# Start-up of a batch-split recommendation network: two weight tiles on ScalarE's queue, centring on ScalarE, zero matmuls between the steps

## The diff under test

The head goes out in two parts, the batch-norm columns first, and the input in four parts by block, all on SyncE's queue. Weight tile 0 goes out in two halves and weight tile 1 behind them on ScalarE's queue. ScalarE takes mean less x for each block (`centre`) and VectorE then does one operation per block (`normalize`) with a negated weight. Tile 0's weights are rounded and split by halves, and its matmuls go by halves. Eight zero matmuls at the start become six, and six more (one of 512 and five of 256 columns) are issued between the steps that make the scale and `diag` (`keep_busy`). GpSimd issues four of the eight transfers that fill the first shifted copy, between two weight tiles, and the number of weight tiles ahead becomes 4 + n // 12 instead of 3 + n // 4. Two clearings on GpSimd move to a later tile.

```diff
--- before.py
+++ after.py
@@ -19,6 +19,7 @@
 NB = BATCH // CORES
 BTILES = NB // P
 BANK = 512
+HALF_BANK = BANK // 2
 HALVES = HID1 // BANK
 GROUP = HALF // EMB
 PHASES = 2
@@ -74,7 +75,7 @@
 BN_COLS, WBL_COLS, MASK_COLS, SE1_COLS = 4 * len(BLOCKS), EMB, P, NATURAL * RED
 HEAD = BN_COLS + WBL_COLS + MASK_COLS + SE1_COLS
 
-WARM_UP = 8
+WARM_UP = 6
 
 FIRST, SECOND, THIRD, STACK = 0, 32, 64, 96
 
@@ -94,6 +95,7 @@
 W2_ROTATION = 6
 
 BN_ORDER = [0, 1, 2, 4, 3]
+BY_QUEUE = 2
 T_ORDER = [1, 0, 2]
 
 SQUEEZE_AT, EXCITE_AT = 4, 8
@@ -156,7 +158,7 @@
     wbl = head[:, BN_COLS:BN_COLS + WBL_COLS]
     mask = head[:, BN_COLS + WBL_COLS:HEAD - SE1_COLS]
     se1 = head[:, HEAD - SE1_COLS:HEAD].rearrange("p (k r) -> p k r", k=NATURAL)
-    bn_work = sb("bn_work", [P, 6, len(BLOCKS)])
+    bn_work = sb("bn_work", [P, 7, len(BLOCKS)])
     diag = sb("diag", [P, P])
     idle = sb("idle", [P, BANK], mybir.dt.bfloat16)
     ident = sb("ident", [P, P])
@@ -200,7 +202,8 @@
         return wraw[:, bt, 0:HID2]
 
     head_in, se_in, ident_in, tail_in, w2_in = (sem(n) for n in ("head_in", "se_in", "ident_in", "tail_in", "w2_in"))
-    x_in = [sem(f"x_in{part}") for part in range(2)]
+    x_in = [sem(f"x_in{part}") for part in range(4)]
+    bn_in, left_split = sem("bn_in"), sem("left_split")
     warm_set, idle_set = sem("warm_set"), sem("idle_set")
     bn_step, bn_root, centred, scaled, diag_ready = (sem(n) for n in ("bn_step", "bn_root", "centred", "scaled", "diag_ready"))
     v_ready = [sem(f"v_ready{blk}") for blk in range(len(BLOCKS))]
@@ -212,7 +215,9 @@
     left_in = [sem(f"left_in{s}") for s in range(LEFT_RING)]
     within_in = [sem(f"within_in{s}") for s in range(WITHIN_RING)]
     w_in = [sem(f"w_in{s}") for s in range(W_RAW)]
-    w_first = sem("w_first")
+
+    w_first = [sem(f"w_first{part}") for part in range(HALVES + 1)]
+    w_half, w_half_lo = sem("w_half"), sem("w_half_lo")
     products, p_hi, p_lo = sem("products"), sem("p_hi"), sem("p_lo")
     w_hi, w_lo = sem("w_hi"), sem("w_lo")
     tile_done = sem("tile_done")
@@ -234,7 +239,7 @@
     shifted = [r for r in rotations if r[1]]
 
     def left_dmas(ph, c):
-        return 8 if (ph, c) == SPLIT_ROTATION else 4
+        return 4
 
     def within_dmas(tile):
         return 4 if tile[0] == "rest" else 8
@@ -273,6 +278,9 @@
         p0 = g % 2 * HALF + r0
         return tab[p0:p0 + rows, ph, g // 2, :]
 
+    def split_runs(ph, c, g):
+        return [(0, group_rows(t_tab, ph, g, c * EMB, HALF - c * EMB)), (HALF - c * EMB, group_rows(t_tab, ph, g, 0, c * EMB))]
+
     with ctx, nc.Block() as block:
 
         @block.sync
@@ -285,6 +293,8 @@
                                      group_rows(v_tab, 1, g, 0, HALF)).then_inc(right_in, 16)
 
             def load_twice(ph):
+                if ph == 0:
+                    sp.wait_ge(t_ready, 2)
                 for copy in range(2):
                     for odd in range(2):
                         sp.dma_start(t_twice[copy * HALF:(copy + 1) * HALF, ph, :, odd, :],
@@ -299,9 +309,10 @@
                 for h, g, j, n in sorted(LEFT_RUNS, key=lambda run: run[1] < 2):
 
                     if (ph, c) == SPLIT_ROTATION:
-                        sp.wait_ge(t_ready, T_ORDER.index(g // 2) + 1)
-                        runs = [(0, group_rows(t_tab, ph, g, c * EMB, HALF - c * EMB)),
-                                (HALF - c * EMB, group_rows(t_tab, ph, g, 0, c * EMB))]
+                        if g // 2 != T_ORDER[0]:
+                            continue
+                        sp.wait_ge(t_ready, 1)
+                        runs = split_runs(ph, c, g)
                     else:
                         runs = [(0, t_twice[c * EMB:c * EMB + HALF, ph, g // 2, g % 2, :])]
                     for r0, src in runs:
@@ -333,9 +344,12 @@
                         move(0, q * HALF // 2, HALF // 2, ph, g, 0)
                         move(1, q * HALF // 2, HALF // 2, ph, g, HALF // 2)
 
-            sp.dma_start(head[:], head_rows).then_inc(head_in, 16)
-            sp.dma_start(wraw[:, 0, :], w1[0]).then_inc(w_first, 16)
-            sp.dma_start(v_tab[:, 0, 2:, :], x_rows[:, 2:, :]).then_inc(x_in[1], 16)
+            sp.dma_start(head[:, 0:BN_COLS], head_rows[:, 0:BN_COLS]).then_inc(bn_in, 16)
+            sp.dma_start(v_tab[:, 0, 0, :], x_rows[:, 0, :]).then_inc(x_in[0], 16)
+            sp.dma_start(head[:, BN_COLS:], head_rows[:, BN_COLS:]).then_inc(head_in, 16)
+            for blk in range(1, NATURAL):
+                sp.dma_start(v_tab[:, 0, blk, :], x_rows[:, blk, :]).then_inc(x_in[blk], 16)
+            sp.dma_start(v_tab[:, 0, NATURAL:, :], x_rows[:, NATURAL:, :]).then_inc(x_in[NATURAL], 16)
 
             sp.dma_start(se2[:], se2_cols).then_inc(se_in, 16)
             load_left(0, 1)
@@ -380,24 +394,41 @@
 
         @block.gpsimd
         def _(pool):
-            nc.gpsimd.memset(ones[:].bitcast(f32), 1.0).then_inc(b2_cleared, 1)
-            nc.gpsimd.memset(b2_parts[:].bitcast(f32), 0.0).then_inc(b2_cleared, 1)
-            for n in range(1, NT):
-
-                ahead = min(W_RAW, 3 + n // 4)
-                if 1 <= n <= 2:
-                    pool.wait_ge(x_in[n - 1], 16)
-                if n >= ahead:
-                    pool.wait_ge(w_lo, n - ahead + 1)
+            def load_split_left():
+
+                ph, c = SPLIT_ROTATION
+                pool.wait_ge(t_ready, 2)
+                for h, g, j, n in LEFT_RUNS:
+                    if g // 2 == T_ORDER[1]:
+                        for r0, src in split_runs(ph, c, g):
+                            rows = src.shape[0]
+                            dst = left[h * HALF + r0:h * HALF + r0 + rows, left_slot(ph, c), j:j + n, :]
+                            pool.dma_start(dst, src.unsqueeze(1).to_broadcast([rows, n, NB])).then_inc(left_split, 16)
+
+            for n in range(BY_QUEUE, NT):
+                ahead = min(W_RAW, 4 + n // 12)
+                if n == BY_QUEUE:
+                    pool.wait_ge(x_in[1], 16)
+                if n == BY_QUEUE + 1:
+                    pool.wait_ge(x_in[NATURAL], 16)
+                if n == ahead:
+                    load_split_left()
+                if n == ahead:
+                    pool.wait_ge(w_half_lo, HALVES)
+                if n > ahead:
+                    pool.wait_ge(w_lo, n - ahead)
                 pool.dma_start(wraw[:, n % W_RAW, :], w1[n]).then_inc(w_in[n % W_RAW], 16)
+                if n == 2 * W_RAW:
+                    nc.gpsimd.memset(ones[:].bitcast(f32), 1.0).then_inc(b2_cleared, 1)
+                    nc.gpsimd.memset(b2_parts[:].bitcast(f32), 0.0).then_inc(b2_cleared, 1)
 
         @block.scalar
         def _(act):
             def round_w(n):
-                if n == 0:
-                    act.wait_ge(w_first, 16)
+                if n == 1:
+                    act.wait_ge(w_first[HALVES], 16)
                 else:
-                    act.wait_ge(w_in[n % W_RAW], 16 * (n // W_RAW + (n % W_RAW > 0)))
+                    act.wait_ge(w_in[n % W_RAW], 16 * (n // W_RAW + (n % W_RAW >= BY_QUEUE)))
                 if n >= W_RING:
 
                     act.wait_ge(tile_done, n - W_RING + 1)
@@ -415,31 +446,36 @@
                 act.wait_ge(t_psum, blk + 1)
                 nc.scalar.activation(t_tab[:, 0, blk, :], bank[:, SMALL + blk, 0:NB], ACT.Copy).then_inc(t_ready, 1)
 
-            def normalize(blk):
-
-                act.wait_ge(centred, BN_ORDER.index(blk) + 1)
-                act.wait_ge(scaled, 1)
+            def centre(blk):
+
                 x = v_tab[:, 0, blk, :]
-                nc.scalar.activation(x, x, ACT.Identity, scale=bn_work[:, 5, blk:blk + 1],
-                                     bias=bn[:, blk, 1:2]).then_inc(v_ready[blk], 1)
-
-
-            act.dma_start(v_tab[:, 0, 0:2, :], x_rows[:, 0:2, :]).then_inc(x_in[0], 16)
+                nc.scalar.activation(x, x, ACT.Identity, scale=-1.0, bias=bn[:, blk, 2:3]).then_inc(centred, 1)
+
+            for h in range(HALVES):
+                cols = slice(h * BANK, (h + 1) * BANK)
+                act.dma_start(wraw[:, 0, cols], w1[0][:, cols]).then_inc(w_first[h], 16)
+            act.dma_start(wraw[:, 1, :], w1[1]).then_inc(w_first[HALVES], 16)
             act.wait_ge(warm_set, 1)
             nc.scalar.activation(warm[:, 1:2], warm[:, 0:1], ACT.Sqrt)
             act.wait_ge(bn_step, 1)
             nc.scalar.activation(bn_work[:, 1, :], bn_work[:, 0, :], ACT.Sqrt).then_inc(bn_root, 1)
-            round_w(0)
+            for blk in range(NATURAL):
+                act.wait_ge(x_in[blk], 16)
+                centre(blk)
+            for h in range(HALVES):
+                cols = slice(h * BANK, (h + 1) * BANK)
+                act.wait_ge(w_first[h], 16)
+                nc.scalar.activation(whi[:, 0, cols], wraw[:, 0, cols], ACT.Copy).then_inc(w_half, 1)
             copy_t(1)
-            normalize(2)
 
             act.wait_ge(products, 1)
             copy_t(0)
             round_w(1)
-            normalize(4)
```

(89 more changed lines are left out.)

## The program it belongs to

```python
x = (emb - bn_mean) * rsqrt(bn_var + 1e-5) * bn_weight + bn_bias      # 2048 x 320
V0 = x.reshape(2048, 40, 8)
A = relu(relu(V0.mean(-1) @ se_w1.T) @ se_w2.T)
Vse = V0 * A[:, :, None]
# for all 780 pairs i < j of the 40 fields, w_bl is 8 x 8:
#   bilinear(V)[i, j] = (V[:, i] @ w_bl.T) * V[:, j]
h = concat([bilinear(Vse), bilinear(V0)]).reshape(2048, 12480)
h = relu(h @ d_w1.T + d_b1)        # 1024 wide
h = relu(h @ d_w2.T + d_b2)        # 512 wide
out = sigmoid(h @ d_w3.T + d_b3)
```

## Baseline

| what | before |
|---|---|
| median of 3 runs | 298.9 us (298.43 to 342.07) |
| profiled execution, own time | 298.29 us |
| span of its slowest core | 296.7 us (cores 295.2 to 296.7) |
| TensorE busy | 289.7 us, 98% of the span |
| VectorE, ScalarE, GpSimd busy | 207.7, 148.9, 52.0 us |
| TensorE's share of the chain that ended last | 96% |
| DMA moved | 67.09 MB, mean 226 GB/s |

### Its profile

How to read it: one execution, slowest core, us unless ns; L and a number is a source line. 1 busy time by engine, 2 the same in 40 slices (tenths; PEclk the granted TensorE clock), 3 DMA queues, 4 the chain that set the end, 5 groups by cost and what they waited for, 6 DMA issues and landing times.

```text
span 296.7 us, 5167 instructions; the slowest of 8 cores (295.2 to 296.7 us)
## 1 busy us (share of the span) xinstructions
PE 289.7 (98%) x1288; PEld 236.7 (80%) x1288; DVE 207.7 (70%) x351; ACT 148.9 (50%) x225; POOL 52.0 (18%) x103
## 2 busy tenths in 40 slices
PE   4899999999999999999999999999999999999996
PEld 1668888888888888888888888888888888888885
DVE  3867879776677667667767677667699967775342
ACT  2567637545544554454455544554776565443110
POOL 1222312212211221122122221221122112100000
PEclk9999999999999999999999999999999999999999
DMA  7599999999999999987968994866956555600000
GB/s 170 173 277 322 303 304 275 313 320 269 317 299 338 292 283 291 286 280 208 291 222 256 306 317 157 296 219 191 268 199 204 178 195 205 205 10 0 0 2 1
DMA packets 30546, 67.09 MB, mean 226 GB/s; under 512 B 4911, under 2 KB 16310, under 8 KB 30518
## 3 DMA queue, kind: packets, MB, share of 16 engines
q0 software_dynamic: 13968, 50.86, 54.2%
q1 hardware_dynamic: 16406, 15.64, 20.0%
q10 hardware_dynamic: 144, 0.26, 0.3%
HBM read 55.34 MB, written 0.00 MB: 187 GB/s over the span
## 4 chain that ended last, share of the span: by engine, by line
PE 96%; DMA 1%; DVE 1%; issue 0%; ACT 0%; DVEq 0%; ACTq 0%
PE bank L693 29%; PE bank L696 29%; PE bank L699 29%; PE bank L661 2%; DMA head<-head_rows 1%; PE bank L727 1%; PE bank L729 1%; PE bank L728 1%; PE bank L738 1%; PE bank L718 1%; PE bank L644 0%; PE bank L688 0%; PE bank L687 0%; PE bank L689 0%; PE bank L681 0%
## 5 line engine op out<-in xcount | busy, mean ns | idle before, releaser
L513 DVE TENSOR_TENSOR wlo<-wraw,whi 128x1024 fp32r<-128x1024 f32 x98 | 120.0, 1225 | 63.8 <-ACT whi L404 63.6
L404 ACT ACTIVATE whi<-wraw 128x1024 fp32r<-128x1024 f32 x98 | 103.9, 1060 | 105.5 <-PE bank L699 101.3
L699 PE MATMUL bank<-whi,plo 128*128 128x512 f32 x380 | 117.1, 389 | 0.0
L693 PE MATMUL bank<-whi,phi 128*128 128x512 f32 x380 | 117.0, 389 | 0.0
L696 PE MATMUL bank<-wlo,phi 128*128 128x512 f32 x380 | 117.0, 389 | 0.0
L392 POOL DMA_DIRECT2D wraw<-w x97 | 51.3, 529 | 204.0 <-DVE wlo L513 196.5
L693 PEld LDWEIGHTS bank<-whi,phi 128*128 128x128 f32 x380 | 71.2, 188 | 15.1 <-issue 0.4
L699 PEld LDWEIGHTS bank<-whi,plo 128*128 128x128 f32 x380 | 71.3, 188 | 14.9
L696 PEld LDWEIGHTS bank<-wlo,phi 128*128 128x128 f32 x380 | 71.3, 188 | 14.8
L412 ACT ACTIVATE phi<-praw 128x256 fp32r<-128x256 f32 x97 | 39.0, 402 | 10.6 <-DVE praw L509 9.2
L521 DVE TENSOR_TENSOR plo<-praw,phi 128x256 fp32r<-128x256 f32 x97 | 40.7, 419 | 0.2 <-DVE praw L509 0.2
(11 more groups left out here) (78 smaller groups left out, 78.0 us busy)
## 6 DMA issues: line engine op xcount, KB each, us to landing
wraw<-w POOLq DMA_DIRECT2D x97, 512.0 KB, 7.0
left<-t_twice SPq DMA_DIRECT2D x26, 128.0 KB, 6.3
w2raw<-w SPq DMA_DIRECT2D x8, 256.0 KB, 11.4
left<-t_twice SPq DMA_DIRECT2D x26, 64.0 KB, 6.5
t_twice<-t_tab SPq DMA_DIRECT2D x8, 128.0 KB, 7.4
within<-t_tab SPq DMA_DIRECT2D x10, 56.0 KB
within<-v_tab SPq DMA_DIRECT2D x10, 56.0 KB
wraw<-w SPq DMA_DIRECT2D x1, 512.0 KB, 5.7
```

Of the source, the lines that this page charges most:

```text
L404: nc.scalar.activation(whi[:, n % W_RING, :], wraw[:, n % W_RAW, :], ACT.Copy).then_inc(w_hi, 1)
L513: nc.vector.tensor_tensor(wlo[:, n % W_RING, :], wraw[:, n % W_RAW, :], whi[:, n % W_RING, :].bitcast(f32), ALU.subtract).then_inc(w_lo, 1)
L693: nc.tensor.matmul(h1_bank(bt, h), whole, w[0][h], start=False, stop=False)
L699: last = nc.tensor.matmul(h1_bank(bt, h), lo, w[0][h], start=False, stop=False)
```

## Expected

TensorE was taken to bound nearly everything, gapless from 16.88 us. Gains ahead of tile 1 of about 0.5, 2.2 and 0.5 us, together 3.2 us, less perhaps a few tenths, took 298.6 us to 295.6 us, between 294.3 and 297.7.

## On the chip

Change in run time: +0.7%.

The changed kernel takes 300.94 us (median, 300.36 to 301.11) against 298.66 us before; the ratio is 1.007, with a 95% interval of 1.0045 to 1.0095. It became slower by about 2.3 us, where 3 us less had been forecast. Some executions are some per cent longer, with a lower granted clock on two or more cores (342.07 us once for the kernel before): the medians count them, and the ratios compare the others.

What follows compares the result with a forecast made beforehand.

Steps and rivals of the forecast that it cites:

- the two gains in TensorE's speed: Before tile 1: tile 0's twelve matmuls in about 2.7 us instead of 5.0 (2.2 us), and quicker projections, about 0.5 us.
- That the start ahead of tile 1 is all that can change: TensorE works without a gap from 16.88 us on, its matmuls there untouched, so any win must make tile 1 start earlier.
- a tile 1 at 13.7 us: Forecast start of tile 1, near 13.7 us instead of 16.88, from gains of together 3.2 us.
- The projection comes 0.5 us earlier: At the start: two centrings of 0.41 us leave VectorE for ScalarE, so the projection, at 8.21 us, comes about 0.5 us earlier.
- Zero matmuls keep TensorE quick: At the start: zero matmuls in TensorE's 2.8 us wait were to prevent the lower speed, 0.51 us a projection or matmul.
- The later issue of weights and the left copies cost some tenths: Between tiles 2 and 5: ScalarE's longer queue and GpSimd's later weight issue may cost a few tenths of a us.
- The way to a slower kernel: Left copies and fewer weight tiles held ahead make TensorE wait 2 us at each of several tiles, near 305.5 us; chance 0.02.

## Looking back

### Why the prediction was wrong

The main cause: the change sends the 512 KB of weight tile 1 out at once on ScalarE's queue, and while they move, the transfers that the start-up waits for go slowly on SyncE's. In the changed kernel 0.96 MB of the two weight tiles had gone through by 8 us, but only 0.23 MB on SyncE's queue. The second part of the head, with the mask, landed 7.9 us after its issue and the second input block 7.7 us after its own. The first projection moved from 8.21 to 10.80 us, and tile 1, from which TensorE works without a gap until 280 us, from 16.88 to 19.59 us. With weight tile 1 alone issued later, behind the first input block, the kernel took 1.0006 of the old time (0.9987 to 1.0026) where the whole change takes 1.007 (1.0045 to 1.0095); the mean start of tile 1 went from 18.21 to 16.41 us, against 15.75 before. With weight tile 1 still sent at once, putting the head back in one transfer left 1.006, and joining the input transfers made it 1.0093, so neither of these brings the time back. With the inputs ahead of it on ScalarE's queue, sending weight tile 1 at once still cost: 300.86 and 301.54 us in two runs, against 298.40 to 300.48 in ten with it sent later. With larger input rows the second block did come earlier (8.27 instead of 9.80 us on average) and the mask later (10.10 instead of 9.52); how much the small packets add to the loss is not settled.

On the slowest core tile 1 was forecast 3.2 us earlier and came 2.7 us later. Of these 5.9 us, 3.1 lie ahead of the first projection, and the rest are the two gains in TensorE's speed, which did not come. Point by point:

- *That the start ahead of tile 1 is all that can change, and that TensorE is bound from there on.* Right for the loss: from tile 1 to the end 279.8 us were needed both before and after. For a gain it is not sure: on the core of the kernel before that started tile 1 earliest, at 14.45 us, it took 281.6 us from there, with a gap of TensorE of 0.68 us between 20 and 30 us. So a tile 1 at 13.7 us might have lost a part of its gain again; no run shows it.
- *The projection comes 0.5 us earlier, since centring leaves VectorE.* This is the main step that failed. It took the arrival of inputs and mask as given and counted only the engines. The engines' part did come sooner: the scale was ready at 6.19 us instead of 7.19. Then VectorE waited 3.85 us for the mask, and the projection came 2.6 us later. The change moved 512 KB into the time before the first projection, and the forecast had no term for that.
- *Zero matmuls keep TensorE quick, worth 2.2 us in tile 0, and 0.5 us in the projections.* The condition was not met, so both gains were nothing. On the slowest core the zero matmuls themselves ran at the lower speed, TensorE stood idle for 3.77 us after the last one of the scale, and tile 0 took 4.96 us as before. With twenty zero matmuls in place of one through that wait, tile 0's matmuls took 0.27 to 0.29 us instead of 0.51 on a core of full granted clock, and the way from the first projection to tile 1 was 6.2 to 6.5 us on six of the eight cores, instead of 7.3 to 8.8 in the changed kernel. So the size of the two gains, 2.7 us, was near what one core shows against the slowest one (2.5 us), and too large for most others. That kernel as a whole took 320 us, as the granted clock of some cores fell later; no run here shows a gain in time from filling the wait. A zero matmul of 512 columns in 0.43 us is 1.2 columns per ns, and the later 0.225 us is 2.3, near the two levels of 1.2 and 2.4 GHz. The forecast took from one core that the granted clock reads 1.00 at either speed. On the slowest core it does so after the change too, and there only the durations tell; but on core 0 of the kernel before it reads 0.50 from 8.5 to 10 us. On core 1 of the changed kernel it shows the lower level too: after 4.46 us without work it reads 0.50 from 10 to 14 us, and tile 0's first four matmuls took 2.04 us. The Trainium skill says in "TensorE: Matmul & The Clock Gate" (Part 1) that an idle TensorE falls back to the lower of these; the rows of core 1 agree.
- *The later issue of weights and the left copies cost some tenths between tiles 2 and 5.* Not seen: TensorE was busy for all of the 10.41 us after 19.59.
- *The way to a slower kernel, repeated waits at several tiles, near 305.5 us.* It did not happen; the loss came once, before tile 0.

What stays open: whether the changed computation is worth anything once the transfers are right. With inputs on a queue of their own and weight tile 1 late, the kernel took 0.9992 of the old time (0.9973 to 1.0011). There the head came late instead, and TensorE again stood idle, for 3.75 us on the slowest core. An arrangement in which head, inputs and mask all land as early as the scale was not tried.

### What to carry to other kernels

While this kernel's TensorE waits for the mask, the DMA engines are 79% busy, and 512 KB sent early came back as a later start of 2.7 us. Before moving a prefetch up, count what the first compute waits for, in bytes and in queue position. Zero matmuls helped tile 0 only where they lasted through the longest wait on the way, so first find what ends that wait, and read the speed from the durations of the matmuls.

### What the runs showed that was not expected

Two queues with work shared the DMA engines by packets more nearly than by bytes: 400 and 418 packets in the first 8 us carried 0.96 and 0.23 MB. With the input rows made 2 KB and more, the counts were 352 and 328 packets and 0.80 and 0.29 MB; with the head in one transfer, 333 and 399 packets and 0.71 and 0.33 MB.

The kernel with nineteen more zero matmuls had four cores at a granted clock of 0.81 from about 17 us until beyond 100 us in its profiled run, and all its five runs took 320.15 to 320.65 us. On core 4:

```profile
13.00:15.00 2.00, 2.00 (x10) 1.62 (x9) 2.00 (x5) 1.64 (x4) 1.16 (x3) 1.00 0.92 238
15.00:17.60 2.60, 2.60 (x12) 0.93 (x10) 2.06 (x4) 1.77 (x4) 2.35 (x4) 0.95 0.91 296
17.60:20.00 2.40, 2.40 (x10) 2.05 (x10) 1.89 (x3) 1.71 (x3) 0.17 (x1) 0.81 0.81 135
...
100.00:200.00 100.00, 100.00 (x397) 83.08 (x396) 63.30 (x101) 45.63 (x67) 17.67 (x34) 0.86 0.76 237
```

Whether the additional work on TensorE at the start brought this on was not tested. The kernel before, too, took about 320 us in two of its eighteen runs beside it (319.54 and 320.11 us).
